# The y product on four 64x64 parts of TensorE, with a new table of slots

### What is the reference?

```python
W = weights[condition]                       # 16 matrices of 64x64, one per batch
y = jnp.einsum('bct,bcd->bdt', x, W)
s_in = jnp.maximum(jnp.max(jnp.abs(y)) / 448.0, 1e-12)
y_q = jnp.round(jnp.clip(y / s_in, -448.0, 448.0))
s_w = jnp.maximum(jnp.max(jnp.abs(weight)) / 448.0, 1e-12)
w_q = jnp.round(jnp.clip(weight / s_w, -448.0, 448.0))
out = x + jnp.einsum('bsi,oi->bso', y_q, w_q) * (s_in * s_w) + bias
```

### What does the change do?

The block-diagonal matrix is gone: `w_sel` holds the two 64x64 matrices one above the other, [128, 64]. Each of the eight matmuls of a pair becomes four, each on a 64x64 part of the array, with 64 channels and 64 times of x as the stationary operand and a 64x64 matrix streaming past. The two batches of a pair go to two PSUM banks, and ScalarE's copy, and its rounding of the two pairs that stay in PSUM, put the order of columns back. The load of `cond_w` moves from ScalarE's queue to the head of SyncE's. The eight weight pieces are loaded beside the first 8 pairs instead of at every third, and the bias at pair 55 instead of 24. The 16 spilled pairs are 4, 7, ..., 49 instead of 2, 5, ..., 47. A table assigns the slots: a spilled pair's slot is free again 6 pairs later, and the weight's slots from pair 39 on; before, spilled pairs had 5 slots of their own. Maxima and clips of the weight move accordingly.

```diff
+HOLD = 6
...
-    spilled = [p for p in range(48) if p % 3 == 2]
+    spilled = list(range(4, 52, 3))
     kept = [p for p in range(LAST) if p not in spilled]
...
+    W_AT = SLOTS - TC
+    W_FREE = 39
+    W_SCALE_AT = 30
+
+    def w_max_at(c):
+
+        return 11 + 2 * c
+
+    def w_clip_at(c):
+
+        return 36 + c
+
+    def place_first():
+
+
+        free = [(0, slot, None) for slot in range(RING, W_AT)]
+        free += [(W_FREE + c, W_AT + c, PAIRS + c) for c in range(TC)]
+        slot_of, before = {}, {}
+        for p in range(LAST):
+            taken = min((f for f in free if f[0] <= p), key=lambda f: f[:2])
+            free.remove(taken)
+            slot_of[p], before[p] = taken[1:]
+            if p in spilled:
+                free.append((p + HOLD, taken[1], p))
+        return slot_of, before
+
+    slot_of, before = place_first()
+
     def y_slot(p):
 
-        if p in spilled:
-            return SLOTS - TRANSIT + spilled.index(p) % TRANSIT
-        return RING + kept.index(p) if p in kept else p % RING
+        return slot_of[p] if p < LAST else p % RING
...
-    W_AT = SLOTS - TRANSIT - TC
-    W_SCALE_AT = 30
-
-    def w_clip_at(c):
-
-        return 34 + c + c // 3
...
-        w_sel = sb("w_sel", [P, SELS, P], F32)
+        w_sel = sb("w_sel", [P, SELS, D], F32)
...
+        y_tiles = ps_y[:, :, :].rearrange("p b (h c d) -> p b h c d", h=2, c=TC)
...
+            sp.dma_start(slots[:, SLOTS, :], cond_w).then_inc(s_wcond, 16)
             for p in range(RING):
                 load_x(p)
             for p in range(LAST):
...
-                if p % 3 == 0 and p // 3 < TC:
-                    c = p // 3
-                    sp.dma_start(w_raw(c), ffn_wt[c * P:(c + 1) * P, :]).then_inc(s_wload[c], 16)
-                if p == 3 * TC:
+                if p < TC:
+                    sp.dma_start(w_raw(p), ffn_wt[p * P:(p + 1) * P, :]).then_inc(s_wload[p], 16)
+                if p == LAST - 1:
                     sp.dma_start(bias[:, :], ffn_b.rearrange("(a o) -> a o", a=1).broadcast_to([P, O])
                                  ).then_inc(s_bias, 16)
...
-                        last = pool.tensor_copy(w_sel[h * C:(h + 1) * C, q, h * D:(h + 1) * D],
+                        last = pool.tensor_copy(w_sel[h * C:(h + 1) * C, q, :],
...
                 for c in range(TC):
-                    last = pe.matmul(ps_y[:, p % 2, c * P:(c + 1) * P], slots[:, p % RING, c * P:(c + 1) * P],
-                                     w_sel[:, p % SELS, :], start=True, stop=True)
+                    for g in range(2):
+                        for h in range(2):
+                            rows = slice(h * C, (h + 1) * C)
+                            t_half, ts = slice(g * C, (g + 1) * C), slice(c * P + g * C, c * P + (g + 1) * C)
+                            last = pe.matmul(y_tiles[t_half, p % 2, h, c, :], slots[rows, p % RING, ts],
+                                             w_sel[rows, p % SELS, :], start=True, stop=True,
+                                             tile_position=(h * C, g * C))
                 last.then_inc(s_y, 1)
...
-            act.dma_start(slots[:, SLOTS, :], cond_w).then_inc(s_wcond, 16)
...
-                before = [q for q in spilled if q < p and y_slot(q) == slot]
-                if before:
-                    act.wait_ge(s_spill[spilled.index(before[-1]) % TRANSIT], 16 * len(before))
-                    act.wait_ge(s_yred, 2 + before[-1] + 1)
-                if W_AT <= slot < W_AT + TC:
-                    act.wait_ge(s_wint, 1 + slot - W_AT + 1)
+                gone = before.get(p)
+                if gone in spilled:
+                    j = spilled.index(gone)
+                    act.wait_ge(s_spill[j % TRANSIT], 16 * (j // TRANSIT + 1))
+                    act.wait_ge(s_yred, 2 + gone + 1)
+                elif gone is not None:
+                    act.wait_ge(s_wint, 1 + gone - PAIRS + 1)
                 act.wait_ge(s_y, RING + p + 1)
-                act.activation(slots[:, slot, :], ps_y[:, p % 2, :], ACT.Copy).then_inc(s_ycopy, 1)
+                act.activation(in_chunks(slots[:, slot, :]), from_tiles(y_tiles[:, p % 2]), ACT.Copy
+                               ).then_inc(s_ycopy, 1)
```

More of the change, by code:

```diff
@@ L213, in _ @@
             pool.memset(ones, 1.0).then_inc(s_ones, 1)
-            pool.memset(w_sel[:, :, :], 0.0).then_inc(s_zero, 1)
             pool.memset(ident, 0.0).then_inc(s_zero, 1)
-            pool.wait_ge(s_zero, 2)
+            pool.wait_ge(s_zero, 1)
             pool.affine_select(out=ident, in_=ident, compare_op=ALU.not_equal, fill=1.0, base=0,
@@ L326, in _, with from_tiles, in_chunks @@
             act.dma_start(cond_raw, cond.rearrange("(a b) -> a b", a=1)).then_inc(s_cond, 16)
-            act.dma_start(slots[:, SLOTS, :], cond_w).then_inc(s_wcond, 16)
             act.sem_inc(s_ycopy, 2)
+            def from_tiles(y):
+                return y.rearrange("p h c d -> p c h d")
+            def in_chunks(y):
+                return y.rearrange("p (c h d) -> p c h d", c=TC, h=2)
             for p in range(PAIRS - 2):
                 slot = y_slot(p)
-                before = [q for q in spilled if q < p and y_slot(q) == slot]
-                if before:
-                    act.wait_ge(s_spill[spilled.index(before[-1]) % TRANSIT], 16 * len(before))
-                    act.wait_ge(s_yred, 2 + before[-1] + 1)
-                if W_AT <= slot < W_AT + TC:
-                    act.wait_ge(s_wint, 1 + slot - W_AT + 1)
+                gone = before.get(p)
[5 more added lines that the diff above has]
+                    act.wait_ge(s_wint, 1 + gone - PAIRS + 1)
@@ L338, in _ @@
                 act.wait_ge(s_y, RING + p + 1)
-                act.activation(slots[:, slot, :], ps_y[:, p % 2, :], ACT.Copy).then_inc(s_ycopy, 1)
-            def round_y(n, y):
-                act.wait_ge(s_main, n + 1)
-                act.activation(x_q[:, n % 2, :], y, ACT.Copy, scale=scal[:, 1:2]).then_inc(s_round, 1)
+                act.activation(in_chunks(slots[:, slot, :]), from_tiles(y_tiles[:, p % 2]), ACT.Copy
+                               ).then_inc(s_ycopy, 1)
             act.wait_ge(s_scal, 2)
@@ L346, in _ @@
             for n in range(PAIRS):
+                if n >= FIRST_BACK:
+                    j = n - FIRST_BACK
+                    act.wait_ge(s_yback[j % 4], 16 * (j // 4 + 1))
+                act.wait_ge(s_main, n + 1)
                 if n < 2:
-                    round_y(n, ps_y[:, n, :])
+                    rounded, y = in_chunks(x_q[:, n % 2, :]), from_tiles(y_tiles[:, n])
                 else:
-                    if n >= FIRST_BACK:
-                        j = n - FIRST_BACK
-                        act.wait_ge(s_yback[j % 4], 16 * (j // 4 + 1))
@@ L353, in _ @@
-                    round_y(n, slots[:, y_slot2(n), :])
+                    rounded, y = x_q[:, n % 2, :], slots[:, y_slot2(n), :]
+                act.activation(rounded, y, ACT.Copy, scale=scal[:, 1:2]).then_inc(s_round, 1)
         @block.vector
@@ L390, in _ @@
                 reduce_y(p, slots[:, y_slot(p), :])
[L391 to L396, removed]
+                for c in range(TC):
+                    if w_max_at(c) == p:
+                        dve.wait_ge(s_wload[c], 16)
+                        link(dve.tensor_reduce(w_max[:, c:c + 1], w_raw(c), axis=AX_X, op=ALU.max,
+                                               apply_absolute_value=True))
+                if p == w_max_at(TC):
                     dve.tensor_reduce(part_max[:, 0:1], w_max[:, :], axis=AX_X, op=ALU.max).then_inc(s_pmax, 1)
```

### What did one profiled run look like?

How to read it: one execution, slowest core, us unless ns; L and a number is a source line. 1 busy time by engine, 2 the same in 40 slices (tenths; PEclk the granted TensorE clock), 3 DMA queues, 4 the chain that set the end, 5 groups by cost and what they waited for, 6 DMA issues and landing times.

```text
span 365.4 us, 5536 instructions
## 1 busy us (share of the span) xinstructions
PE 344.6 (94%) x2054; PEld 220.3 (60%) x2054; DVE 269.0 (74%) x286; ACT 138.1 (38%) x127; POOL 40.7 (11%) x145
## 2 busy tenths in 40 slices
PE   0999999799998968999999999999999999999996
PEld 0999999799998953444444444444444444444442
DVE  0388878489765663787787787887877877877876
ACT  1355555355554523233233233233233332332330
POOL 2222222158422200000000000000000000000000
PEclk9999999899999996999999999999999999999999
DMA  8999999999999310999999999999999999999996
GB/s 309 381 317 412 418 418 416 414 419 416 419 402 339 112 50 0 264 357 352 363 368 352 366 359 357 373 349 384 351 386 346 382 322 309 314 284 310 306 300 245
DMA packets 33571, 121.87 MB, mean 334 GB/s; under 512 B 3729, under 2 KB 3730, under 8 KB 33554
## 3 DMA queue, kind: packets, MB, share of 16 engines
q1 hardware_dynamic: 33408, 121.13, 91.3%
q10 hardware_dynamic: 146, 0.52, 0.4%
HBM read 79.69 MB, written 41.94 MB: 333 GB/s over the span
## 4 chain that ended last, share of the span: by engine, by line
PE 88%; DMA 7%; DVE 2%; ACT 1%; issue 0%; SPq 0%; POOLq 0%; ACTq 0%; POOL 0%; DVEq 0%
PE ps_o L298 61%; PE ps_y L282 27%; DMA slots<-in_ffn_wt 4%; DMA y_dram<-slots 2%; DMA slots<-in_cond_w 2%; DVE y_max L385 1%; DVE w_max L394 0%; ACT x_q L343 0%; ACT slots L339 0%; DVE slots L428 0%; PE ps_o L275 0%; SPq L156 0%; PE ps_o L270 0%; POOLq L223 0%; ACTq L326 0%
## 5 line engine op out<-in xcount | busy, mean ns | idle before, releaser
L298 PE MATMUL ps_o<-w_qt,x_q 128*128 128x512 f16 x1024 | 223.8, 382 | 2.0 <-DVE x_q L415 2.0
L298 PEld LDWEIGHTS ps_o<-w_qt,x_q 128*128 128x128 f16 x1024 | 100.7, 98 | 124.6 <-issue 5.6
L282 PE MATMUL ps_y<-w_sel,slots 128*128 128x128 f32 x1024 | 119.8, 281 | 10.8 <-POOL w_sel L229 8.9
L343 ACT ACTIVATE x_q<-slots,scal 128x1024 int16<-128x1024 f32 x62 | 71.3, 1151 | 146.4 <-PE ps_o L298 146.4
L282 PEld LDWEIGHTS ps_y<-w_sel,slots 128*128 128x128 f32 x1024 | 118.8, 197 | 11.3 <-issue 10.1
L428 DVE SCALAR_TENSOR_TENSOR slots<-ps_o,scal,slots 128x1024 f32<-128x1024 f32 (+1 forms) x65 | 82.3, 1267 | 47.9 <-PE ps_o L298 47.8
L385 DVE TENSOR_REDUCE y_max<-slots 128x1 f32<-128x1024 f32 x62 | 74.5, 1218 | 32.1 <-ACT slots L339 31.7
L339 ACT ACTIVATE slots<-ps_y 128x1024 f32<-128x1024 f32 x62 | 63.4, 1024 | 64.0 <-PE ps_y L282 61.6
L422 DVE TENSOR_TENSOR slots<-slots,bias 128x1024 f32<-128x1024 f32 x64 | 77.9, 1218 | 0.0
L229 POOL COPY w_sel<-slots 64x64 f32 x128 | 30.1, 235 | 84.1 <-PE ps_y L282 73.1
L415 DVE TENSOR_SCALAR x_q<-x_q 128x1024 f16<-128x1024 int16 x64 | 26.8, 419 | 1.3 <-ACT x_q L343 1.3
(11 more groups left out here) (17 smaller groups left out, 3.6 us busy)
## 6 DMA issues: line engine op xcount, KB each, us to landing
slots<-in_x SPq DMA_DIRECT2D x126, 512.0 KB, 5.9
out<-slots SPq DMA_DIRECT2D x63, 512.0 KB, 6.5
y_dram<-slots SPq DMA_DIRECT2D x16, 512.0 KB, 9.1
slots<-y_dram SPq DMA_DIRECT2D x16, 512.0 KB, 7.3
slots<-in_ffn_wt SPq DMA_DIRECT2D x8, 512.0 KB, 10.8
slots<-in_cond_w ACTq DMA_DIRECT2D x1, 512.0 KB, 5.9
bias<-in_ffn_b SPq DMA_DIRECT2D x1, 512.0 KB, 14.5
out<-slots SPq DMA_DIRECT2D x2, 256.0 KB, 2.0
```

The costliest lines, as they stand in the source:

```text
L282: last = pe.matmul(ps_y[:, p % 2, c * P:(c + 1) * P], slots[:, p % RING, c * P:(c + 1) * P], w_sel[:, p % SELS, :], start=True, stop=True)
L298: return pe.matmul(ps_o[:, buf, half_out], x_q[:, buf, c * P:(c + 1) * P].bitcast(F16), w_qt[:, c, half_out], start=(c == 0), stop=(c == T ...
L343: act.activation(x_q[:, n % 2, :], y, ACT.Copy, scale=scal[:, 1:2]).then_inc(s_round, 1)
```

### What were the times without the change?

| | before |
|---|---|
| time, median of 3 runs (range) | 367.63 us (366.19 to 368.49) |
| the profiled execution's own time | 367.11 us |
| span of the profiled execution | 365.4 us |
| TensorE busy (matmul) | 344.6 us, 94% |
| TensorE weight load busy | 220.3 us, 60% |
| VectorE busy | 269.0 us, 74% |
| ScalarE busy | 138.1 us, 38% |
| GpSimd busy | 40.7 us, 11% |
| moved by DMA | 121.87 MB, mean 334 GB/s |

### What did the forecast say?

DMA traffic was to replace TensorE as the first stage's limit, ending it at about 119 us instead of 133 (terms 2, 111, 3 and 2 us). Then 367.6 - 14 + 1 = 354.6, stated as 354 us, range 348 to 367.

### What happened to the run time?

The kernel now needs 8.8% more time.

The changed kernel takes 400.27 us (median of 4 runs, 399.6 to 401.17), the kernel before 368.06 us beside it: a ratio of 1.0883, 95% interval 1.0831 to 1.0934. It is 32 us slower.

The account below looks back on a forecast made before the run.

Parts of the forecast that it names:

- 2 us for thin flow at the start and for more instructions to fetch: First stage: 2 us added to the transfer time for thin flow at the start and more instructions to fetch.
- the forecast's 111 us of transfers over 64 pairs: First stage: 89 transfers of 0.524 MB, 46.7 MB in all, take 111 us at 419 GB/s.
- The forecast's terms, 2, 111, 3 and 2 us: First stage: 2 until start, 111 transfers, 3 last pair and maximum, 2 thin flow and instruction fetch; end about 119 us.
- What the four parts do for the array: TensorE's y product, first stage: four parts at once take 16 x 56 ns, 0.9 us a pair instead of 1.80.
- The rival that was named for the other side: First stage: small stationary loads go one after another, 3.6 us a pair, kernel about 465 us; chance of slower 0.19.
- The clock: TensorE: some of its new idle time may lower its granted clock and cost a microsecond.
- The transfers: First stage: DMA traffic remains the limit once TensorE stops being it; stage ends at about 119 us instead of 133.
- all of the 14 us: First stage: ends about 14 us earlier, and this gain lies on the chain in full.
- The second stage: After the first stage: unchanged, it only starts earlier; TensorE is busy in nearly all of it.

### Why was the prediction wrong?

**The main cause.** The forecast was 354 us, faster by 14, and the kernel became 32 us slower, 400.27 us. TensorE runs out of instructions. Four 64x64 matmuls in place of one 128x128 take 128 instructions a pair instead of 32; they arrive in blocks of 256, one for every two pairs (34 packets on the instruction queue against 10 before, for 6,144 more instructions). A block can be used only some time after the last one is used up: TensorE stands still for about 3 us at each while the DMA engines are full, and 1.9 us on average (59.6 us over 32 blocks). The profile shows no semaphore that ended these 59.6 us of waits. With the same matmuls in the same order, but in two loops, so that only three of eight turns of eight pairs have to be fetched, the kernel took 368.24 us; over 27 us, most of them its second and third turn, not one block was fetched and these waits came to 0.4 us. With the full-array matmuls put back and everything else of the change kept it took 360.15 us, without any such wait.

**The step that failed** is the term "2 us for thin flow at the start and for more instructions to fetch". It counted the instructions as bytes: 6,144 more of 64 bytes are 0.4 MB, 1 us at 419 GB/s. But the price of a block is the time until it can be used, and not its bytes. The transfer takes 1.0 us by the trace, the next pass begins 1.4 us after it, and while the DMA engines are full the packet starts to move only 4 us after the burst before it began: about 6.5 us together. In the stretch where the DMA engines are full, bursts begin at 14.82, 21.25, 27.86 and 34.45 us, one block every 6.5 us or 3.3 us a pair, where 1.74 us was needed (the forecast's 111 us of transfers over 64 pairs). Before, 32 instructions a pair at 1.80 us made one block last 14.4 us, so that nothing of it showed in the trace. What could have been read there is only the demand: 18 instructions a microsecond before, 73 at the pace that was forecast, four times what that trace had shown in this stage. (The forecast's terms, 2, 111, 3 and 2 us, also add up to 118 and not 119 us; beside 34 us that is nothing.)

The Trainium skill, "Runtime: NRT & Kernel Launch", section "Instruction fetch mechanics", gives the block as 16 KiB or 256 instructions and calls the cost of crossing a block's end "mostly hidden". The trace agrees on the block (34 packets, 0.56 MB) and not on the cost (59.6 us). The same section gives TensorE room for 2,048 instructions, and then says that only two blocks are held, so that a jump further back has to fetch. The run in loops fits the first and not the second: a turn of about 1,050 instructions, over four blocks, was repeated with no packet on the instruction queue from 31 to 58 us.

**What the four parts do for the array** was forecast as 0.9 us a pair, if all four work at once. Nearly right at the full clock: with the code in place, 128 passes took 2.10 to 2.14 us, 1.06 us a pair or 17 ns a pass, against 112.6 ns a pass of twice the columns on the full array. The rival that was named for the other side, small weight loads one after another at 56 ns, 465 us in all, didn't happen. The direction came from something that the text had priced at a microsecond or two.

**The clock** was priced at a microsecond. It fell further than that suggests, as a consequence of the same waits, but what it cost isn't shown. After a gap of 3.27 us in TensorE's work, with more of 2.4 to 3.3 us following, the granted clock stood at 0.50, the 1.2 GHz level, from 16 to 43 us, and a burst of 127 passes took 3.69 us instead of 2.1. The mean over the first 168 us is 0.79 instead of 0.99, and the passes of the stage are busy for 95.4 us or 1.49 us a pair. While the DMA engines were full this was hidden: the next burst could begin only 6.5 us after the last, so that one of 3.69 us ended before its successor's code was there. In the kernel with the two loops the clock was at 1.00 from 33 to 58 us, when the code was in place.

**The transfers** were to take over as the limit at 119 us. In stretches they did: in the kernel with the two loops TensorE waited for x, five times and 6.3 us in all, from 31 to 58 us, while 414 GB/s flowed. In the changed kernel they can't, since loads of x are asked for by finished pairs: from 46 us to the end of the stage the flow is mostly 240 to 310 GB/s, and less in the last 20 us. With half of x left out from the ninth pair on, which cuts the traffic from 47 to 32 MB, the kernel took 378.71 us and its issue waits fell from 59.6 to 44.7 us, so the full queues make the blocks later, but aren't all of it.

**The rest of the change is good.** With the old full-array matmuls and the new slots, spills, early weight loads and cond_w first in the queue, the kernel took 360.15 us, 8 us less than before (ratio 0.9779, interval 0.9727 to 0.9832). The first stage's last product ends at 126.1 instead of 133.0 us. The forecast had ascribed all of the 14 us to the parts of the array; half of them needed no parts at all. TensorE's first wait for `w_sel`, 6.3 us instead of 8.9, shows 2.6 us of it; what else belongs to which of these moves wasn't tried.

**The second stage** was said to be unchanged, and is: 232 us from the end of the first to the end of the kernel, before and after.

### What carries over to other kernels?

When a matmul is cut into smaller ones, count instructions per microsecond, not only columns: here 256 instructions arrived every 5.0 us on average, 6.5 us with full DMA engines, and work that used them up faster stood still. A wait put down to "issue" that comes back after the same number of instructions, with as many packets on the engine's instruction queue, is that limit. Put the stage into a loop before its matmuls are made smaller, and compare with the large matmuls even then: here the small ones in loops took 368.24 us, the large ones unrolled 360.15; and when one diff holds a bold change and a set of quiet ones, run the quiet ones alone, since here they were worth 8 us and the bold one cost 40.

### What did the runs show of the hardware that was not expected?

- Two parts of 64 rows and 128 columns gained nothing: 107 ns a pass (1,401 in 150 us, clock 1.00), as long as a pass of the full array, while four parts of 64x64 came to 17 ns a pass. Both stream 64 columns, so the difference isn't in the streaming; they differ in the weight load, 128 columns against 64, and in the split by columns. The Trainium skill, "TensorEngine Tiling (Array Packing)", section "Key Properties", says that different parts can execute weight loads and matmuls in parallel. The run with four parts agrees (17 ns a pass, against 56 ns if one followed the other at the full array's rate per column), the run with two row parts shows no gain from it (107 ns); which of the two differences is responsible wasn't tried.
- A loop body of about 1,050 TensorE instructions stays in the engine: no packet on its instruction queue from 31 to 58 us, most of which are its second and third turn.
- A block of instructions costs much more than its bytes: 16.4 KB arrived every 6.5 us at 410 GB/s of other traffic, and every 4.3 us on average with a third of the stage's traffic taken away. The transfer was 1.0 us of it and the time from landing to the next pass 1.4 us, in both.
